# SyncE waits for the first expert's weights before it issues the other three

### What does this kernel compute?

```python
x = x + cross_attention(layernorm(x), ctx_2048)
x = x + L0(layernorm(x))        # latent attention, then the first mixture, 8 experts
x = x + cross_attention(layernorm(x), ctx_2048, mask)
x = x + L1(layernorm(x))        # the second mixture, 32 experts

# first mixture: one shared expert for every token, and the best 2 of 7 routed ones
def expert_ffn(x, wg, wu, wd):                 # wg, wu: 512x256   wd: 256x512
    return (silu(x @ wg) * (x @ wu) / 8.0) @ wd
out = expert_ffn(x, sh_gate, sh_up, sh_down) \
    + sum(w[..., e:e+1] * expert_ffn(x, r_gate[e], r_up[e], r_down[e]) for e in range(7))

# second mixture: no shared expert, the best 8 of 32, wg, wu: 512x192, wd: 192x512
out = sum(w_e * ((silu(x @ wg[e]) * (x @ wu[e])) @ wd[e]) for e in range(32))
```

### What does the change do?

In both mixtures `KNOWN_EXPERTS` is 1. SyncE issues the loads of the first expert, waits until they have landed, counts `ready` up, and then issues the loads of the second, third and fourth expert. Before, it issued the loads of all four and then waited for each in turn. The loads themselves, their sizes and their order stay as they were, as do all other engines' programs and the loop that loads the later experts.

```diff
@@ def mixture
         KNOWN, LISTED_AT = max(SHARED, 1), 4
+        KNOWN_EXPERTS = max(moe.first, 1)
@@ SyncE
             for u in range(RING):
                 load(u, u)
-            for u in range(RING):
+                if u < KNOWN_EXPERTS:
+                    sp.wait_ge(loaded[u], loaded_0 + moe.loads)
+                    sp.sem_inc(S["ready"], 1)
+            for u in range(KNOWN_EXPERTS, RING):
                 sp.wait_ge(loaded[u], loaded_0 + moe.loads)
                 sp.sem_inc(S["ready"], 1)
             sp.wait_ge(S["tiled"], 1)
```

### What did one profiled run look like?

How to read it: one execution, slowest core, us unless ns; L and a number is a source line. 1 busy time by engine, 2 the same in 40 slices (tenths; PEclk the granted TensorE clock), 3 DMA queues, 4 the chain that set the end, 5 groups by cost and what they waited for, 6 DMA issues and landing times. The chain is left out here.

```text
span 1947.4 us, 33637 instructions
## 1 busy us (share of the span) xinstructions
PE 1578.6 (81%) x8846; PEld 1207.7 (62%) x8847; DVE 1346.9 (69%) x2659; ACT 1017.5 (52%) x1941; POOL 889.6 (46%) x654
## 2 busy tenths in 40 slices
PE   4478898898884799999466530899999999999991
PEld 3445666566553577777355430688788788778881
DVE  6736867677662667676474330799999999989992
ACT  1124635455340566665111100688888888878880
POOL 4100010201123124544125576478888888778881
PEclk9588999999996899999655555899999999999996
DMA  9135344253504337754611023487888778898768
GB/s 324 56 77 131 88 113 114 66 152 83 136 2 146 122 105 167 163 106 83 205 64 39 28 69 88 117 214 151 205 171 180 178 176 207 199 224 182 128 125 285
DMA packets 170843, 266.20 MB, mean 137 GB/s; under 512 B 21856, under 2 KB 97504, under 8 KB 169024
## 3 DMA queue, kind: packets, MB, share of 16 engines
q0 software_dynamic: 52624, 113.84, 29.0%
q1 hardware_dynamic: 118128, 151.24, 26.4%
HBM read 150.55 MB, written 87.33 MB: 122 GB/s over the span
## 5 line engine op out<-in xcount | busy, mean ns | idle before, releaser
L1573 DVE TENSOR_TENSOR moe_w_lo<-moe_w_up,moe_w_hi 128x1536 fp32r<-128x1536 f32 (+1 forms) x216 | 408.7, 1892 | 22.7 <-ACT moe_w_hi L1459 22.7
L1459 ACT ACTIVATE moe_w_hi<-moe_w_up 128x1536 fp32r (+3 forms) x216 | 343.2, 1589 | 21.2 <-SPq L1361 21.2
L1400 POOL DMA_INDIRECT moe_rows<-moe_rows,moe_ids x200 | 314.4, 1572 | 68.1 <-issue 58.2
L1668 PE MATMUL psum<-moe_w_hi,moe_rows_hi 128*128 128x384 f32 (+1 forms) x864 | 322.9, 374 | 18.4 <-DVE moe_rows_lo L1567 18.4
L1669 PE MATMUL psum<-moe_w_lo,moe_rows_hi 128*128 128x384 f32 (+1 forms) x864 | 304.0, 352 | 0.0
L1670 PE MATMUL psum<-moe_w_hi,moe_rows_lo 128*128 128x384 f32 (+1 forms) x864 | 303.7, 352 | 0.0
L1694 PE MATMUL psum<-moe_w_down,moe_hid_t 128*128 (+1 forms) x544 | 268.8, 593 | 1.8 <-DVE moe_tail_t L1561 1.2
L1416 POOL DMA_INDIRECT moe_sum<-moe_res,moe_ids x100 | 165.5, 1655 | 101.6 <-ACT moe_res L1496 53.0
L1416 POOL DMA_INDIRECT moe_other<-moe_res,moe_ids x100 | 168.0, 1680 | 90.7 <-ACT moe_res L1496 46.2
L1567 DVE TENSOR_TENSOR moe_rows_lo<-psum,moe_rows_hi 128x512 fp32r<-128x512 f32 x216 | 148.9, 689 | 54.6 <-issue 43.2
L1668 PEld LDWEIGHTS psum<-moe_w_hi,moe_rows_hi 128*128 128x128 f32 x864 | 164.1, 190 | 26.3 <-DVE moe_rows_lo L1567 18.8
(11 more groups left out here) (270 smaller groups left out, 2928.6 us busy)
## 6 DMA issues: line engine op xcount, KB each, us to landing
moe_w_up<-in_L_ffn_w_gate SPq DMA_DIRECT2D x32, 384.0 KB
moe_w_up<-in_L_ffn_w_up SPq DMA_DIRECT2D x32, 384.0 KB
q_st<-q_hi SPq DMA_DIRECT2D x64, 128.0 KB, 2.8
k_st<-k_hi SPq DMA_DIRECT2D x64, 128.0 KB, 2.9
k_st<-k_lo SPq DMA_DIRECT2D x64, 128.0 KB, 3.2
q_st<-q_lo SPq DMA_DIRECT2D x64, 128.0 KB, 3.1
moe_w_down<-in_L_ffn_w_down SPq DMA_DIRECT2D x32, 256.0 KB
moe_w_down<-in_L_ffn_w_down SPq DMA_DIRECT2D x64, 128.0 KB
```

Of the source, the lines that this page charges most:

```text
L1400: pool.indirect_dma_start(rows[u][:, :], None, d["rows"], bass.IndirectOffsetOnAxis(ids[:, t:t + 1], 0)).then_inc(gathered[u], 16)
L1459: sc.activation(w_hi[u % SPLITS][:, :], w_up[:, bass.ds(at * DC, DC), :].rearrange("p a n -> p (a n)"), ACT.Copy).then_inc(T["wh"], 1)
L1573: v.tensor_tensor(w_lo[u % SPLITS][:, :], w_up[:, bass.ds(at * DC, DC), :].rearrange("p a n -> p (a n)"), w_hi[u % SPLITS][:, :].bitcast(F ...
L1668: mm(ps[:, 2 + i, 0:2 * I], hi, w_h, start=(k == 0), stop=False)
```

### How fast was the old version?

| | before |
|---|---|
| median of 3 executions | 1947.14 us |
| the three executions | 1941.29, 1947.14, 1947.68 us |
| the profiled execution: its own time, its span | 1949.34 us, 1947.4 us |
| PE, VectorE, ScalarE, GpSimd busy, share of the span | 81%, 69%, 52%, 46% |
| mean granted TensorE clock, share of full speed | 0.878 |
| first load of the first mixture issued, from the start of the span | 614.98 us |
| first load of the second mixture issued | 1163.27 us |

### What did the forecast say?

The prediction took the first mixture's start to be bound by SyncE's issuing of sixteen loads. A split 12 us earlier, with nothing from the second mixture, gave 1947.1 - 12 = 1935 us, between 1929 and 1943.

### Faster or slower?

Run time stayed within half a per cent, down by 0.43%.

| | before | after |
|---|---|---|
| median | 1947.33 us (6 runs, 1941.29 to 1948.49) | 1938.05 us (6 runs, 1934.70 to 1938.95) |
| ratio, 95% interval | | 0.9957, 0.9941 to 0.9972 |
| the profiled execution: its own time, its span | 1949.34, 1947.4 us | 1937.60, 1935.7 us |
| mean granted TensorE clock | 0.878 | 0.879 |
| first mixture: first load issued, first split | 614.98, 637.64 us | 614.55, 625.06 us |

What follows compares the result with a forecast made beforehand.

Steps and rivals of the forecast that it cites:

- The wait ends with the issuing and not with the data: First mixture's first split: its 21.16 us wait ends 0.17 us after SyncE issues the last of sixteen loads.
- The first expert has landed by 624.6 us: First mixture's start: 3 MB are through at about 624.6 us, so the split starts near 625.6 instead of 637.6.
- the term of a microsecond for the wait and the count: First mixture's first split: about a microsecond between the data being through and the split's start.
- The other three experts land by about 648 us at no cost: First mixture: 4.5 MB issued from 625 us land by about 648; the second expert is wanted only after 16 tiles.
- All later stages start 12 us earlier: After the first mixture's first split: all later stages follow it and should start 12 us earlier.
- The second mixture gives nothing: Second mixture's start: its first product at 1226.44 waits for GpSimd's table, with all loads issued by 1189.45; no gain.
- pushed back by about 8 us: Second mixture: three experts' loads go out about 8 us later and still end before the table.
- The sum, 12 us, 1935 us: Whole kernel: 1947.1 - 12 = 1935 us, the gain all from the first mixture's start.
- The strongest way to the other side: Both mixtures: later loads hit list writes and table reads; first saves nothing, second starts 6 us later, 1953 us; slower 0.04.

### Why was the prediction right, and how far its size held?

The main cause is shown: before the change ScalarE did not wait for the first expert's weights, which had landed, but for SyncE, which could count them ready only after it had issued twelve more loads. With SyncE left as it was and ScalarE waiting for the first expert's own load count, the first split came 9.55 us after the first load was issued, against 22.66 us before and 10.51 us with the change; that kernel took 1940.02 us, 9.9 us under before, and no load was postponed in it.

Point by point:

- *The wait ends with the issuing and not with the data.* Right. With the wait put behind the third expert's loads the split started 0.18 us after SyncE had issued the last of them, 14.06 us after the first load.
- *The first expert has landed by 624.6 us, from 3 MB in the DMA slices, so the split starts near 625.6.* Right: 625.06 us, with a mixture that began 0.43 us earlier. The working takes for granted that the later experts' data come behind the first's; the kernel in which ScalarE waits for the data itself bears that out, with 9.55 us. Of the term of a microsecond for the wait and the count no row shows the size: the kernels in which SyncE counts first took 9.60 to 10.51 us, so it is under a microsecond and not told from scatter.
- *The other three experts land by about 648 us at no cost.* Right in that it cost nothing: they end at about 650 us, and the second expert's first split is at 701.99, so the slack is some 50 us.
- *All later stages start 12 us earlier.* The traces agree: the wait is 12.15 us shorter, the second mixture's first product comes 12.92 us earlier, the span is 11.7 us shorter. From the split to the end the profiled execution takes 1309.8 us before and 1310.6 us after, so under 1 us is given back.
- *The second mixture gives nothing.* Right as far as the runs resolve it: with the second mixture alone changed the kernel took 1949.84 us against 1949.89 (interval of the ratio 0.9996 to 1.0040), and in one session the full change and the change in the first mixture alone differed by 1.1 us. One step of the argument missed: the three experts' loads were to be pushed back by about 8 us there. The second expert's first load was issued 8.39 us after the mixture's first load, but that was already 5.46 us before the change, so it moved by 2.9 us; and SyncE issued all twenty loads of that mixture (five for each expert) in 27.24 us (1145.12 to 1172.36) against 26.18 before (1163.27 to 1189.45), 1 us more. The lists are read only 25 us later, so the miss had no weight.
- *The sum, 12 us, 1935 us.* The mechanism held and the size nearly: 9.3 us in the first measurement (5.5 to 11.5 by its interval), 11.8 us when the same kernel was timed again. The interval of the first excludes 12 us by a little; the traces and the repetition show no term that was left out, and what made the first measurement smaller stays open.

The strongest way to the other side, lists that hold the first product, did not happen, though the first mixture's lists did come later. GpSimd read the table at 640.56 us, 2.1 us later than before (638.46). TensorE uses the table behind the fourth tile, at 656.19, 31.13 us after the split; before, it used it at 668.54, 30.90 us after the split.

### What carries over to other kernels?

Where a consumer waits on a count that the issuing engine raises in program order, look for loads that this engine issues between the first load and the count: the consumer pays for their issuing, not only for its data. In the trace it shows as a wait that ends a fraction of a microsecond after the last issue row. It can be mended in two ways that measured alike here (9.3 and 11.8 us against 9.9 us): count the first buffer before issuing the rest, or let the consumer wait on the load's own count, which postpones nothing; and the same edit gained nothing that could be measured where another wait, here that for the lists of the second mixture, ends later.

### What did the runs show of the hardware?

Issuing was not free here once the first loads were under way. In the kernel before, the first four loads of the first mixture (1.5 MB) were issued in 1.96 us (614.98 to 616.94), the sixteen (6 MB) took 22.49 us, with single pairs of 256 KB loads holding SyncE for 3.7 to 5.0 us:

```profile
614.98 0.38 SPq L1350 DMA_DIRECT2D moe_w_up<-in_L_ffn_sh_gate  x1
...
618.63 3.69 SPq L1353 DMA_DIRECT2D moe_w_down<-in_L_ffn_r_down  x2
...
624.87 4.03 SPq L1353 DMA_DIRECT2D moe_w_down<-in_L_ffn_r_down  x2
```

Over those 22.49 us the 16 DMA engines were 95% busy and moved 273 GB/s; what it was that held SyncE, no run tested. That the sequencer's time to initiate a DMA is usually small relative to the DMA itself is what the Trainium skill says (DMA: Bandwidth & Descriptors, Issuing engines are not separate DMA queues). It held for the first four loads, which took 1.96 us to issue and landed some 8 us later (7.6 us to the split where ScalarE waits for the data itself, 8.4 us with the change); for the sixteen the trace differs, since issuing took 22.49 us of the some 30 us until the burst of data had ended, at about 645 us.

With ScalarE and VectorE at work earlier, two of GpSimd's list instructions took longer. Timeline of the kernel after, GpSimd and VectorE:

```profile
626.39 0.96 POOL L1387 DMA_INDIRECT moe_slots<-entry,slot  x1 [0.31 <-issue]
627.66 2.59 POOL L1387 DMA_INDIRECT moe_slots<-entry,slot  x1 [0.30 <-issue]
...
640.56 2.65 POOL L1394 DMA_INDIRECT moe_table<-moe_slots,moe_block  x1 [10.32 <-DMA moe_slots<-entry,slot]
```

```profile
627.12 2.29 DVE L1577 TENSOR_TENSOR moe_w_lo<-moe_w_up,moe_w_hi 128x2048 fp32r<-128x2048 f32 x1 [8.88 <-ACT moe_w_hi L1463]
...
640.05 2.28 DVE L1577 TENSOR_TENSOR moe_w_lo<-moe_w_up,moe_w_hi 128x2048 fp32r<-128x2048 f32 x1
```

A list write takes 0.96 us alone, and 2.59 us where it begins 0.54 us into VectorE's subtraction of two weight tiles; it ends 0.84 us after that does. The table read, 1.01 us before, takes 2.65 us and ends 0.88 us after such a subtraction. In the kernel where ScalarE waits for the data the same read takes 2.93 us and ends 0.89 us after one. In the changed kernel traced again the read falls at 636.34, with no subtraction under way, and takes 1.01 us. The write at 626.39, which begins 0.73 us ahead of the subtraction, keeps its 0.96 us. No run took VectorE's work away, so this is a reading of the traces and not a test. The Trainium skill says that a VectorE instruction with two SBUF inputs contends with a GpSimd instruction that reads SBUF, the on-chip memory in which these tiles and lists lie (SBUF — State Buffer, Who interferes with whom); the rows above agree with it.
